# The last second-product block of an MLP issued among the next stage's first partial sums, with other changes of order

## What was changed

Six things move; the arithmetic and the number of products stay.

- `w2_15` of the last MLP tile is no longer issued before the FFN. Its four parts follow the gate and up partial sums of g = 0 to 3 of the FFN's block j = 0. ScalarE evacuates its result (`t_out`) in two halves, after `silu` and `hidden_hi` of block 0.
- The two `folded_lo` of tile 3, p = 1 (blocks 6 and 7 of stage B's weights) stand ahead of the last spectral products of that tile instead of behind them.
- Decoding: 5 blocks in tile 1 from j = 4 (before 6 from j = 2), and 6 in tile 2 from j = 4 (before 5). The waits for the stores stand at each load of a weight instead of ahead of the last tile.
- GpSimd's spectra in the FFN's first tile: 2, 3, 3, 3, 3, 3, 1 steps in blocks 1 to 7 (before 3, 3, 4, 3, 3, 2 in blocks 1 to 6).
- At the end of an FFN tile, ScalarE rounds the first part of the next operand (`rhi0`) ahead of the last `silu`.
- The down products of the last three blocks of the last tile go in the order of `LAST_DOWNS`: both remaining products of row blocks 0 and 1 first, then those of 2, then 3. A one-column square root ahead of the last norms goes.

```diff
@@ -145,10 +145,11 @@
     DVE_EXTRA.setdefault(14 + _s // 2, []).extend(f"{n}{_s}" for n in ("rstd", "norm"))
 
 
-POOL_C = {1: Z_STEPS[:3], 2: Z_STEPS[3:6], 3: Z_STEPS[6:10], 4: Z_STEPS[10:13], 5: Z_STEPS[13:16], 6: Z_STEPS[16:]}
+POOL_C = {1: Z_STEPS[:2], 2: Z_STEPS[2:5], 3: Z_STEPS[5:8], 4: Z_STEPS[8:11], 5: Z_STEPS[11:14], 6: Z_STEPS[14:17],
+          7: Z_STEPS[17:]}
 IFFT_AFTER = {8: [0], 9: [1, 2], 10: [3]}
 ACT_C_EARLY = {j + 1: [f"odd{s}" for s in IFFT_AFTER[j]] for j in IFFT_AFTER}
-ACT_C_LATE = {4: ["zhi0"], 7: ["zhi1"]}
+ACT_C_LATE = {5: ["zhi0"], 7: ["zhi1"]}
 ACT_C_END = [f"std{s}" for s in range(KT)]
 DVE_C_EARLY = {j + 1: [f"{n}{s}" for s in IFFT_AFTER[j] for n in ("y_lo", "y_hi", "stat", "aggr")] for j in IFFT_AFTER}
 DVE_C_LATE = {5: ["zlo0"], 7: ["zlo1"]}
@@ -157,6 +158,10 @@
 W2_LAG = 2
 EARLY = N_BW - NM
 FOLD_FROM = 1
+
+
+LAST_DOWNS = [(NI - 3, s) for s in range(KT)] + [(NI - 2, 0), (NI - 2, 1), (NI - 1, 0), (NI - 1, 1)]
+LAST_DOWNS += [(NI - 2, 2), (NI - 1, 2), (NI - 2, 3), (NI - 1, 3)]
 
 
 def b_names():
@@ -187,7 +192,7 @@
 
 def decoded_at(t, j):
 
-    first, count, j0 = {1: (0, 6, 2), 2: (6, 5, 4)}.get(t, (0, 0, 0))
+    first, count, j0 = {1: (0, 5, 4), 2: (5, 6, 4)}.get(t, (0, 0, 0))
     i = (j - j0) // 2
     return first + i if 0 <= i < count else None
 
@@ -220,7 +225,7 @@
         if j == 9:
             act.append("std")
     pe += [f"tr{k}" for k in range(KT)]
-    act += [f"silu{NI - 1}"] + [f"rhi{k}" for k in range(KT)] + [f"hi{NI - 1}"]
+    act += ["rhi0", f"silu{NI - 1}"] + [f"rhi{k}" for k in range(1, KT)] + [f"hi{NI - 1}"]
     pool += [f"mul{NI - 1}", f"lo{NI - 1}"]
     dve += [f"rlo{k}" for k in range(KT)] + ["norm2", "norm3"]
     return pe, act, dve, pool
@@ -868,8 +873,8 @@
             for t in range(1, NT - 1):
                 mlp(t, True, next_operand, lambda j: keep(t, j - 1))
 
-            def transposed_hi(first_bank, sem_pe, at, steps, sem_act):
-                for k in range(KT):
+            def transposed_hi(first_bank, sem_pe, at, steps, sem_act, ks=range(KT)):
+                for k in ks:
                     act.wait_ge(sem_pe, at(f"tr{k}"))
                     nc.scalar.activation(rhs[:, 0, k], ps[:, first_bank(k)], ACT.Copy).then_inc(sem_act, steps.step(f"rhi{k}"))
 
@@ -879,15 +884,17 @@
                     return d[i].rearrange("q (h n) -> q h n", h=2)
 
                 if j < NI:
+                    act.wait_ge(st_gu, 16 * j + 16)
                     act.wait_ge(pe_b, PB.at(NT - 1, f"w1_{j}"))
                     act.dma_start(arena[:, gu_slot(j)].bitcast(F32), words(gu_d, j)).then_inc(ld_gu_w, 16)
                 if 0 <= j - W2_LAG < NI:
+                    act.wait_ge(st_dn, 16 * (j - W2_LAG) + 16)
                     act.wait_ge(pe_b, PB.at(NT - 1, f"w2_{j - W2_LAG}"))
                     act.dma_start(arena[:, dn_slot(j - W2_LAG)].bitcast(F32), words(dn_d, j - W2_LAG)
                                   ).then_inc(ld_dn_w, 16)
 
-            act.wait_ge(st_gu, 16 * NI)
-            act.wait_ge(st_dn, 16 * NI)
+            keep(NT - 2, NH - 1)
+            keep(NT - 2, NH)
             mlp(NT - 1, True, lambda t: transposed_hi(lambda k: 6 + k % 2, pe_b, lambda n: PB.at(t, n), AB, act_b),
                 lambda j: load_weights(j - 1) if j else None)
 
@@ -947,6 +954,8 @@
             def after_gate(t, j, first, last=False):
                 if j:
                     silu(t, j - 1, first)
+                if first and j == 1:
+                    t_out(NT, (0, 1))
                 if j == 1 and not first:
                     y_out(t, 0)
                     y_out(t, 1)
@@ -954,6 +963,8 @@
                     hidden_hi(t, j - 1, first)
                 if j == 1 and not first:
                     y_out(t, 2)
+                if first and j == 1:
+                    t_out(NT, (2, 3))
                 if first:
                     extra(NT, ACT_C_LATE.get(j, []), True)
                 elif j in (3, 4):
@@ -969,7 +980,7 @@
 
             def ffn(t, first, start, last=False):
 
-                for j in range(start, NI if last else NI + 1):
+                for j in range(start, NI):
                     if j > start:
                         before_gate(t, j, first)
                     after_gate(t, j, first, last)
@@ -982,13 +993,16 @@
                         after_gate(t, j, False)
 
             def next_from_ring(t, first):
-                transposed_hi(lambda k: NBANK // 2 + k, pe_c, lambda n: PC.at(t, n), AC, act_c)
+                if first:
+                    before_gate(t, NI, first)
+                transposed_hi(lambda k: NBANK // 2 + k, pe_c, lambda n: PC.at(t, n), AC, act_c, range(1))
+                after_gate(t, NI, first)
+                transposed_hi(lambda k: NBANK // 2 + k, pe_c, lambda n: PC.at(t, n), AC, act_c, range(1, KT))
                 hidden_hi(t, NI - 1, first)
 
             act.wait_ge(gu_scaled, 1)
             nc.scalar.activation(warm[:, :], consts[:, C_EPS:C_EPS + 1], ACT.Silu).then_inc(warmed, 1)
             before_gate(0, 0, True)
-            t_out(NT, range(KT))
             ffn(0, True, 0)
             next_from_ring(0, True)
             extra(NT, ACT_C_END, True)
@@ -1013,8 +1027,6 @@
                                      ).then_inc(fin_norm, 1)
 
 
-            act.wait_ge(warmed, 1)
-            nc.scalar.activation(warm[:, :], consts[:, C_EPS:C_EPS + 1], ACT.Sqrt).then_inc(warmed, 1)
             for s in range(KT):
                 act.wait_ge(last_rows, s + 1)
                 if s >= 2:
@@ -1207,7 +1219,7 @@
                         tt(rhs[:, 1, k], stage[:, k], rhs[:, 0, k].bitcast(F32), ALU.subtract
                            ).then_inc(dve_a, VA.step(f"rlo{k}"))
 
-                for n in early_folds(t, p) if (t, p) != (NT - 1, 1) else ():
+                for n in early_folds(t, p):
                     folded_lo(n)
                 if (t, p) == (0, 0):
                     dve.wait_ge(i_hi, 1)
@@ -1239,8 +1251,6 @@
                     stt(wrk[:, 2:4], one(W[5]), 1.0, wrk[:, 2:4], ALU.subtract, ALU.mult).then_inc(dve_a, did("u"))
                     after("u")
                 tt(wrk[:, 2:4], x2, wrk[:, 2:4], ALU.subtract).then_inc(dve_a, did("ux"))
-                for n in early_folds(t, p) if (t, p) == (NT - 1, 1) else ():
-                    folded_lo(n)
 
             dve.wait_ge(w_lo[1], pieces_before(len(WEIGHTS)))
             for t in range(NT):
@@ -1613,7 +1623,8 @@
                 tr((0, 1))
                 w2(t, NH - 2, first)
                 tr((2, 3))
-                w2(t, NH - 1, first)
+                if not last:
+                    w2(t, NH - 1, first)
 
             mlp(0, True, False)
             with pe.Fori(1, NT - 1) as t:
@@ -1676,6 +1687,13 @@
                 for j in range(NI):
                     for g in range(KT):
                         partial(t, j, g, first)
+                        if first and j == 0:
+                            if g == 0:
+                                pe.wait_ge(dve_b, VB.at(NT - 1, f"lo{NH - 1}"))
+                            h = [hid[:, (NH - 1) % 2, l] for l in range(2)]
+                            mm = product(ps[:, g], weights(b_slot(2 * NH - 1), g), h, False, True)
+                            if g == KT - 1:
+                                mm.then_inc(pe_b, PB.step(f"w2_{NH - 1}"))
                         if 2 <= j < stop:
                             mm = down(t, j - 2, g, first)
                         elif j < 2 and not first:
@@ -1691,11 +1709,10 @@
                         pe.wait_ge(ld_stage, t * 16 + 16 * (2 * NT + 2))
                     pe.wait_ge(*left(t, ring[first][k - 4]))
                     transpose(k, NBANK // 2 + k, pe_c, PC)
-                for j in range(stop - 2, NI) if last else ():
-                    for s in range(KT):
-                        mm = down(t, j, s, first, True)
-                        if j == NI - 1:
-                            mm.then_inc(last_rows, 1)
+                for j, s in LAST_DOWNS if last else ():
+                    mm = down(t, j, s, first, True)
+                    if j == NI - 1:
+                        mm.then_inc(last_rows, 1)
 
             ffn(0, True, False)
             with pe.Fori(1, NT - 1) as t:
```

## The computation

```python
def attn(x, Wq, Wk, Wv, Ws, Wt, W1, b1, W2, b2):
    x_hat = fft(x) + cumsum(conj(fft(x @ Wq)) * fft(x @ Wk) * fft(x @ Wv), axis=-2)
    t_args = conj(fft(x @ Ws)) * x_hat
    tr = concatenate([t_args.real, t_args.imag], axis=-1)      # 2048 x 1024
    h = relu(tr @ W1 + b1) @ W2 + b2                           # hidden width 2048
    x_hat = x_hat + fft(x @ Wt) * complex(h[..., :d], h[..., d:]) - fft(x @ Ws) * t_args
    return real(ifft(x_hat, axis=-1))

def ffn(x, gate_up_packed, gate_up_scales, down_packed, down_scales):
    w_gu = dequant_fp4(gate_up_packed, gate_up_scales, 128)    # [2 * 1408, 512]
    w_down = dequant_fp4(down_packed, down_scales, 128)        # [512, 1408]
    gate, up = split(x @ w_gu.T)
    y = (silu(gate) * up) @ w_down.T
    return y / sqrt(mean(y * y, axis=-1) + 1e-6)

x = layernorm(x + attn(x, ...)); x = layernorm(x + ffn(x, ...))
```

## Baseline

| | |
|---|---|
| median of 3 runs | 964.22 us |
| profiled execution, own time | 965.39 us |
| its span | 963.5 us |
| TensorE (PE) busy | 930.7 us, 97% |
| VectorE (DVE) busy | 674.0 us, 70% |
| ScalarE (ACT) busy | 413.6 us, 43% |
| GpSimd (POOL) busy | 246.2 us, 26% |
| mean granted TensorE clock | 0.992 of full speed |

### One profiled run, no edit

One profiled execution on the slowest core, in us unless ns is written; L12 is line 12 of the kernel. 1 busy time (PEld: TensorE's weight loads), 2 busy tenths in 40 slices (PEclk: granted clock), 3 DMA queues, 4 the chain that ended last, 5 costly groups with the idle time before them and its releaser, 6 DMA issues. The chain is left out here.

```text
span 963.5 us, 12654 instructions
## 1 busy us (share of the span) xinstructions
PE 930.7 (97%) x4272; PEld 768.8 (80%) x4272; DVE 674.0 (70%) x1028; ACT 413.6 (43%) x696; POOL 246.2 (26%) x201
## 2 busy tenths in 40 slices
PE   6999999999989999999999999999999999999995
PEld 6988888888877888788888888886787877877874
DVE  7978897989757635966285632246777688697786
ACT  5543424343335433434433442244436644545545
POOL 1200000000012106400640082008833333343434
PEclk9999999999998999999999999999999999999998
DMA  7112222203247502643243257320203003002002
GB/s 269 41 66 88 109 87 93 104 25 128 109 174 262 176 28 94 212 149 131 95 166 118 107 220 253 132 88 22 66 1 132 0 1 132 0 0 87 1 1 87
DMA packets 34316, 97.65 MB, mean 101 GB/s; under 512 B 3552, under 2 KB 5728, under 8 KB 33376
## 3 DMA queue, kind: packets, MB, share of 16 engines
q1 hardware_dynamic: 20160, 51.49, 14.8%
q10 hardware_dynamic: 9504, 28.84, 8.5%
q0 software_dynamic: 4608, 16.78, 4.9%
HBM read 64.59 MB, written 32.51 MB: 101 GB/s over the span
## 5 line engine op out<-in xcount | busy, mean ns | idle before, releaser
L1500 PE MATMUL ps<-rhs,arena 128*128 128x512 f32 x576 | 225.5, 392 | 5.0 <-DVE arena L1138 4.7
L1501 PE MATMUL ps<-rhs,arena 128*128 128x512 f32 x576 | 225.3, 391 | 0.0
L1502 PE MATMUL ps<-rhs,arena 128*128 128x512 f32 x576 | 225.0, 391 | 0.0
L1371 DVE SCALAR_TENSOR_TENSOR praw<-ps,gus,praw 128x512 f32<-128x512 f32 x264 | 183.0, 745 | 59.9 <-PE ps L1657 59.6
L1143 DVE TENSOR_TENSOR hid<-act_h,hid 128x512 fp32r<-128x512 f32 x64 | 54.9, 857 | 155.5 <-ACT hid L771 155.3
L1656 PE MATMUL ps<-rhs,arena 128*128 128x512 f32 x352 | 139.0, 395 | 3.0 <-DVE rhs L1335 2.5
L1657 PE MATMUL ps<-rhs,arena 128*128 128x512 f32 x352 | 137.2, 390 | 0.0
L1500 PEld LDWEIGHTS ps<-rhs,arena 128*128 128x128 f32 x576 | 108.7, 189 | 28.1 <-DVE arena L1138 5.1
L1502 PEld LDWEIGHTS ps<-rhs,arena 128*128 128x128 f32 x576 | 108.7, 189 | 22.9
L1501 PEld LDWEIGHTS ps<-rhs,arena 128*128 128x128 f32 x576 | 108.7, 189 | 22.2
L638 POOL TENSOR_TENSOR act_h<-act_h,praw 128x512 f32<-128x512 f32 x43 | 56.6, 1317 | 195.9 <-ACT act_h L912 192.5
(11 more groups left out here) (179 smaller groups left out, 1411.8 us busy)
## 6 DMA issues: line engine op xcount, KB each, us to landing
praw<-w_d POOLq DMA_DIRECT2D x18, 512.0 KB, 4.0
wrk<-w_d POOLq DMA_DIRECT2D x14, 512.0 KB, 4.9
gu_d<-gu_out ACTq DMA_DIRECT2D x11, 512.0 KB, 2.9
dn_d<-dn_out ACTq DMA_DIRECT2D x11, 512.0 KB, 2.8
arena<-gu_d ACTq DMA_DIRECT2D x11, 512.0 KB, 3.4
arena<-dn_d ACTq DMA_DIRECT2D x11, 512.0 KB, 5.2
stage<-xT_d SPq DMA_DIRECT2D x4, 1024.0 KB, 4.9
spill_t<-wrk SPq DMA_DIRECT2D x8, 512.0 KB, 3.1
```

The lines of the kernel that those rows point to most:

```text
L1371: stt(acc(j, i), ps[:, bank[first][name, j, g]], gus[:, 2 * j + i, g:g + 1], acc(j, i), ALU.mult, ALU.add).then_inc(dve_c, VC.step(f"{name ...
L1500: nc.tensor.matmul(o, w_h, x_h, start=first, stop=False)
L1501: nc.tensor.matmul(o, w_h, x_l, start=False, stop=False)
L1502: return nc.tensor.matmul(o, w_l, x_h, start=False, stop=last)
```

## Measured

The edit saved 0.91% of the run time.

The changed kernel takes 956.54 us (median of 4 runs, 955.23 to 957.2) against 964.71 us for the kernel before in the same comparison. By the medians it is faster by 8.2 us. The ratio over all these runs is 0.9909, with a 95% interval of 0.989 to 0.9927; by it the gain is 8.8 us, 0.9%.

What follows compares the result with a forecast made beforehand. TensorE was taken to bound the kernel, busy for 930.7 of 963.5 us; savings in its idle time, clock and tail, less 1.1 us for later decoding, summed to 12.7 us, giving 952 us, range 948 to 957.5 us.

Steps and rivals of the forecast that it cites:

- The direction: Whole kernel: faster by over 0.5% at chance 0.91, within 0.5% at 0.07, slower at 0.02.
- The sum of 12.7 us: Whole kernel: the expected savings less the 1.1 us cost of later decoding, giving a forecast of 952 us.
- two weight loads issued earlier: First MLP tile: loads of blocks 8 and 9 issued some 8 us earlier close TensorE's 4.7 us gap; counted as 7 us.
- Clock: Behind the first MLP tile's gap: about 1.9 us lost at clock 0.50 and 0.75 us at 0.85 go too.
- Decoding: MLP tiles: starting at j = 4 removes the 1.5 us `hid` wait; one more down block ending tile 2 costs about 1.1 us.
- The last second product among the first partial sums: At 650 us: interleaving `w2_15` saves about 0.9 us of TensorE's PSUM bank waits.
- GpSimd's even steps: FFN's first tile: spreading GpSimd's spectra evenly saves about 1.7 of 2.5 us of waits.
- The next operand ahead of `silu`: Three tile ends: splitting the next operand earlier saves about 0.5 us at each, 1.5 of 2.5 us.
- The tail: Kernel's end: the first square, at 950.79 us before, can start 1.2 us earlier.
- the end follows: Kernel's end: VectorE's chain behind the first square is full, so its 1.2 us earlier start also moves the end.

## Looking back

### Why the prediction was right, and where its sum was too large

The forecast was 952 us with a range of 948 to 957.5; the kernel took 956.54 us, 1 us inside the upper end of the range. The direction and the largest cause were right. The sum of 12.7 us was 4.5 us too large, so the time lies in the range by the range's width and not by a good sum.

**The main cause: two weight loads issued earlier, 5.7 to 5.9 of 8.2 us.** The forecast said that splitting MLP weight blocks 6 and 7 ahead of the last spectral products frees two buffers some 8 us sooner, that the loads of blocks 8 and 9 then go ahead of the crowd of transfers, and that TensorE's 4.7 us gap and the half clock behind it go, for 7 us. This move alone, made in the kernel before, brought 5.9 us (965.45 to 959.57), and the full change without it lost 5.7 us (962.24 against 956.54). With the splits early but the two loads held back until the spectra were done, the gap returned at 5.9 us and the time was 962.97 us, so the issue time of the loads is the cause, and not the room on VectorE. An early issue counts twice here: with the full change the loads also landed 3.7 to 4.4 us after it, where they took 7.1 to 7.8 us before and 7.4 to 8.2 us when held back.

The forecast took for granted that no later block would be late, and that is where its 7 us were at risk. With the move alone, 1.5 us of TensorE's wait came back one pair of blocks later, at block 11, which lies in the same crowd of transfers. In the profile of the full change only about 0.2 us came back there, and TensorE gained 7.25 us over this tile. What decides between the two was not tried.

**Clock.** The forecast counted 1.9 us at clock 0.50 and 0.75 us at 0.85 behind the gap. In the kernel before, TensorE ran at its 2.4 GHz level ahead of the gap (granted clock 1.00) and at about half of it, 1.2 GHz, in the window after (0.50). The gap of 1.5 us left with the move alone had a granted clock of 1.00 in the windows around it; the gaps of 4.5 us (the full change without the move) and 5.9 us (with the loads held back) were followed by windows at 0.51 and 0.56. So removing most of a gap had removed all of the clock's loss.

**Decoding: forecast +1.5 and -1.1 us, measured +1.5 and -1.2 in waits.** The forecast said that starting the FP4 decoding two blocks later in MLP tile 1 removes a wait of TensorE for a hidden block, and that one more down block decoded at the end of tile 2 costs a wait for the next operand. The first wait (1.5 us) is gone, and one of 1.2 us has come where tile 3 begins; in TensorE's progress they are worth 1.8 and 1.5 us. Before, the first decoding ran beside GpSimd's spectra. One operation of it on a down block took 1.37 us there and 0.34 us in the changed kernel, where GpSimd had finished. VectorE's timeline, before and after:

```profile
384.06 1.37 DVE L1296 TENSOR_SCALAR praw<-praw,shift 128x256 int32<-128x256 int32 x1
```

```profile
392.01 0.34 DVE L1306 TENSOR_SCALAR praw<-praw,shift 128x256 int32<-128x256 int32 x1
```

The Trainium skill's page "SBUF — State Buffer", section "SBUF: two separate sides", says that VectorE and GpSimd share one pair of ports, and that a GpSimd operation and a VectorE operation in a two-port mode, or with two inputs in SBUF where GpSimd reads SBUF too, hold it in turn, each for a whole instruction, with the other blocked meanwhile. The durations agree: beside GpSimd's operations of 1.3 to 1.7 us, VectorE's single decoding operations took 1.3 to 1.7 us as well, and 0.3 to 0.7 us without them; the mode of a VectorE operation stands in no row. The price of moving the decoding back is the down block now decoded behind the last block of tile 2, 3.2 us ahead of the next tile's operand (`rhs`), for which TensorE waits:

```profile
542.66 0.35 DVE L1306 TENSOR_SCALAR praw<-praw,shift 128x256 int32<-128x256 int32 x1
...
544.60 1.29 DVE L1331 TENSOR_TENSOR dn_out<-praw 128x512 fp32r<-128x512 f16 x2
...
545.81 2.49 DVE L1339 TENSOR_TENSOR rhs<-stage,rhs 128x512 fp32r<-128x512 f32 x4
...
546.64 0.47 PE L1510 MATMUL ps<-rhs,arena 128*128 128x512 f32 x1 [1.22 <-DVE rhs L1339]
```

**The last second product among the first partial sums, and GpSimd's even steps: forecast 0.9 + 1.7 = 2.6 us, measured 2.0.** From the first matmul of the last tile's `w2_14` to the transposes that end the FFN's first tile, the kernel before takes 722.61 - 640.70 = 81.91 us and the changed one 715.00 - 635.10 = 79.90 us. The two moves were not run apart, but the starts of the matmuls show where the 2.0 us lie. Through the first partial sums TensorE gains 0.9 us, as forecast; 0.5 us of it is lost again at the first down product, which starts in both kernels 0.1 us behind GpSimd's split of block 0. The blocks after it bring the other 1.7 us, as forecast for GpSimd's steps. The step that failed is that the 0.9 us would stay; about 0.3 us did.

**The next operand ahead of `silu`: forecast 0.5 us at each of three tile ends, measured 0 at the first and 0.6 at each of the two others.** The forecast was that ScalarE rounding the first part of the next operand earlier shortens TensorE's wait at every tile end. At the two later ends the wait of 0.73 us is gone. At the first the step failed. ScalarE does round the operand earlier there, but VectorE, which makes its low part, is still at the statistics of the last normalized rows, and TensorE waits 1.06 us as it had waited 1.07. The changed kernel:

```profile
715.63 0.60 ACT L879 ACTIVATE rhs<-ps 128x512 fp32r<-128x512 f32 x1
...
716.54 0.69 DVE L1278 BATCH_NORM_STATS2 bns<-wrk 128x6 f32<-128x512 f32 x1
...
717.48 2.45 DVE L1345 TENSOR_TENSOR rhs<-ps,rhs 128x512 fp32r<-128x512 f32 x4
...
718.28 0.47 PE L1667 MATMUL ps<-rhs,arena 128*128 128x512 f32 x1 [1.06 <-DVE rhs L1345]
```

**The tail: forecast 1.2 us, measured 0.4.** The forecast was that with the first row block's down products done earlier, its square starts 1.2 us sooner and the end follows. The first square starts 3.32 us before the last matmul ends, against 2.01 us before; VectorE's chain behind it is unchanged, and its last operation ends 1.3 us earlier seen from that matmul. But from that operation to the end of the span, where the last rows are stored, it is 3.6 us (950.80 to 954.41 us) and not 3.0 (960.56 to 963.55 us), which gives 0.6 us back. It is 3.6 us in all three kernels with the new end and 3.0 us in both with the old one, so this belongs to the change; which part of it was not tried. The new order also makes TensorE itself lose 0.3 us at the products of the last hidden block. So the step "the end follows" failed in part.

**The start, not in the forecast: 1.9 us lost in the one profile.** In the first 24 us TensorE is busy for 12.95 us against 14.85 us. The change touches nothing there. In the issue times of the first loads, one small load takes 3.18 us to issue against 1.31 us before, and the loads behind it shift by about as much. First the kernel before, then the changed one:

```profile
4.43 1.31 SPq L427 DMA_DIRECT2D consts<-cst_d  x1
...
10.87 0.33 SPq L435 DMA_DIRECT2D ev<-wT_d  x1
```

```profile
4.46 3.18 SPq L432 DMA_DIRECT2D consts<-cst_d  x1
...
12.80 0.33 SPq L440 DMA_DIRECT2D ev<-wT_d  x1
```

With the two loads held back, a kernel whose start is the same instructions, this issue took 1.81 us and TensorE was busy for 14.45 us of the first 24. The loss thus does not follow from the moved instructions; what sets it was not tried. Only the profiled run shows its start, so how much of it is in the median of 956.54 us is open. That part of the miss would be bad luck and no wrong step.

Matmul by matmul the pieces account for the two spans. The changed kernel loses 1.97 us at the start, gains 7.25 in MLP tile 0 and 1.79 in tile 1, loses 1.47 where tile 3 begins, gains 2.01 in the FFN's first tile, 1.24 at the two later tile ends and 0.4 in the tail, and loses 0.1 elsewhere: together 9.1 us, by which the spans differ. In this profile, then, the sum of 12.7 us was too large mainly in the tail (0.8 us), at the first down product (0.5) and at the first tile end (0.5), and it could not know the start (2.0).

### What to carry to other kernels

When an engine waits for data that a DMA brings, look not only at the transfer but at what released its buffer: a 1.3 us operation that frees a buffer, moved ahead of work that frees none, let two loads go before the crowd and was worth 5.7 to 5.9 of the 8.2 us. Before counting such a gap in full, look at the next loads in the same crowd, since one of them may become the next wait. An operation put earlier on one engine gains nothing where the engine that follows is busy with other work: check the engine behind it at each place, not at one. And an earlier last operation is not yet an earlier end: the stores behind it gave half of the gain in the tail back.

### What the runs showed of the hardware that was not expected

The same small load at the start took 1.31 to 3.18 us to issue in five kernels with the same start (1.31, 1.51, 1.81, 3.04 and 3.18 us), and the start of TensorE's work moved with it by up to 1.9 us. The same two 512 KB loads landed 3.5 to 4.4 us after their issue when they went out at 272 to 275 us, ahead of the stores and the 1 MB load, and 7.0 to 8.2 us after it when they went out at 280 to 283 us, beside them. Of three loads issued together behind that 1 MB load, the time until VectorE folded the second block was 5.3 us in the changed kernel and 6.8 us in the kernel with the early split alone, with the same issue order, enough to make 0.2 or 1.5 us of waiting.
